# Queries 64 wide in 64x64 tiles, four-byte copies on ScalarE, and a new order of items

### What does this kernel compute?

```python
x = x + topk_attn(layernorm(x))            # 8 largest scores of each query
z = layernorm(x); h = rms(z, n1_w)
q = rms(heads(h @ wq.T), qn_w); k = rms(heads(h @ wk.T), kn_w); v = heads(h @ wv.T)
s = q @ k.T * 8 ** -0.5                    # causal, 16 heads
ao = softmax(s) @ v @ wo.T                 # first 32 columns set to 0
y = z + ao; xf = rms(y, n2_w)
x = x + y + weighted sum of two of four experts(xf)
```

### What does the change do?

- The queries are kept 64 wide, without zero blocks: `qst` halves, and the clearing of it goes.
- Queries are transposed as 64x64 tiles, row half to the same column half, so that the result needs no picking of blocks.
- The first score pass runs as pairs of matmuls on the two diagonal 64x64 tiles of the array, its mask too.
- Transposed keys and queries are copied from PSUM as four-byte words, two bf16 values in one, in one copy in place of two halves. All of `takeQ` and `takeQ2` is on ScalarE. ScalarE's `moreh` copies words too, and ScalarE copies the bf16 identity once at the start.
- SCHEDULE, order and banks, is another list (not shown beyond two lines).

```diff
-        "takeQ": "vvvv",
-        "takeQ2": "aavaaaav",
+        "takeQ": "aaaa",
+        "takeQ2": "aaaaaaaa",
...
-idle.0@7 lower.0 root.0 ln.0 ln.1 agg.0 ln.2 ln.3 agg.1 xn.0 root.1 fold.0@2 idle.1@0 idle.2@1 idle.3@3 xn.1 xT.0@4 xn.2 takefold.0 fold.1@6 takeX.0
+pads.0 ln.0 ln.1 takefold.0 root.0 root.1 idle.0@2 fold.0@4 agg.0 fold.1@2 ln.2 ln.3 idle.1@1 idle.2@4 idle.3@7 takefold.1 xT.0@1 takeX.0 takeq.0
...
-        qst = sb("qst", [P, PAIRS, NG, 2, 2, R], BF16)
+        qst = sb("qst", [P, PAIRS, NG, 2, R], BF16)
...
+        def words(ap):
+            return ap.bitcast(F32)
...
-            copy(kst[:, :, t * P:(t + 1) * P], bank_of("keyT", t).bitcast(BF16).rearrange("p (n k) -> p n k", n=PAIRS)).then_inc(side_signal("takeK", t), 1)
+            copy(words(kst[:, :, t * P:(t + 1) * P]), bank_of("keyT", t).rearrange("p (n k) -> p n k", n=PAIRS)).then_inc(side_signal("takeK", t), 1)
...
-            t4 = bank_of("qT", g).bitcast(BF16).rearrange("p (n x) -> p n x", n=PAIRS)
-            for a in range(2):
-                rr = slice(SLOT * a, SLOT * a + SLOT)
-                ins = copy(stack(g)[rr, :, SLOT * a:SLOT * a + SLOT], t4[rr, :, SLOT * a:SLOT * a + SLOT])
-            ins.then_inc(side_signal("takeQ", g), 1)
+            t4 = bank_of("qT", g)[:, 0:PAIRS * SLOT // 2].rearrange("p (n x) -> p n x", n=PAIRS)
+            copy(words(stack(g)), t4).then_inc(side_signal("takeQ", g), 1)
...
-            t5 = bank_of("qT2", n).bitcast(BF16)[:, 0:CH].rearrange("p (n a h i) -> p n a h i", n=4, h=2, a=2)
-            for a in range(2):
-                rr = slice(SLOT * a, SLOT * a + SLOT)
-                ins = copy(qst[rr, 4 * quad:4 * quad + 4, g, :, a, :], t5[rr, :, a])
-            ins.then_inc(side_signal("takeQ2", n), 1)
+            t5 = bank_of("qT2", n)[:, 0:4 * SLOT // 2].rearrange("p (n x) -> p n x", n=4)
+            copy(words(stack(g)[:, 4 * quad:4 * quad + 4, :]), t5).then_inc(side_signal("takeQ2", n), 1)
...
-            for a in range(2):
-                blocks = qst[SLOT * (1 - a):SLOT * (2 - a)].rearrange("p n g h a i -> p (n g) (h a i)")
-                v.memset(blocks[:, :, SLOT * a:SLOT * a + SLOT].bitcast(F32), 0.0).then_inc(queries_clear, 1)
...
+            def turn_queries(bank, g, pairs):
+
+                for i, p in enumerate(pairs):
+                    for a in range(2):
+                        rr, at = half_rows(a), AT[2] + SLOT * (2 * p + a)
+                        last = nc.tensor.transpose(bank.bitcast(BF16)[rr, i * SLOT:(i + 1) * SLOT], pad[rr, g, at:at + SLOT], identb[rr, rr])
+                return last
...
-                            last = mm(both[:, at:at + wdt], ql, kst[:, p + i, k0:k0 + wdt], start=True, stop=not diag)
-                            if diag:
-                                last = mm(both[:, at + wdt - 2 * P:at + wdt], identb[:], mask_q, start=False, stop=True)
+                            for rr in (half_rows(0), half_rows(1)):
+                                last = mm(both[rr, at:at + wdt], stack(g)[rr, p + i, :], kst[rr, p + i, k0:k0 + wdt], start=True, stop=not diag)
+                            for rr in (half_rows(0), half_rows(1)) if diag else ():
+                                last = mm(both[rr, at + wdt - 2 * P:at + wdt], identb[rr, rr], mask_q[rr], start=False, stop=True)
```

More of the change, by code:

```diff
@@ L165 @@
 SCHEDULE = """
-idle.0@7 lower.0 root.0 ln.0 ln.1 agg.0 ln.2 ln.3 agg.1 xn.0 root.1 fold.0@2 idle.1@0 idle.2@1 idle.3@3 xn.1 xT.0@4 xn.2 takefold.0 fold.1@6 takeX.0
-q.0@4 takefold.1 ln.4 ln.5 takeq.0 xn.3 xT.1@6 ln.6 ln.7 takeX.1 scores.0@2 agg.2 scores.1@0 root.2 top.0 q.1@1 choose.0 top.1 vo.0@3 takeq.1 choose.1
-negm.0 negm.1 xn.4 scores.2@4 xn.5 takevo.0 xn.6 xT.2@5 exp.0 xn.7 top.2 exp.1 scores.3@3 takeX.2 select.0 negm.2 select.1 choose.2 turn.0@6 turn.1@0
-bias.0 takeT.0 q.2@1 top.3 takeT.1 exp.2 choose.3 av.0@5 takeq.2 av.1@2 rden.0 negm.3 select.2 scores.4@6 rden.1 bias.1 x1.0 exp.3 x1.1 stats.0
@@ L170 @@
[L170 to L193, removed]
@@ L194 @@
-out.4 down.5@5 down.6@4 out.5 down.7@0 out.6 out.7
+pads.0 ln.0 ln.1 takefold.0 root.0 root.1 idle.0@2 fold.0@4 agg.0 fold.1@2 ln.2 ln.3 idle.1@1 idle.2@4 idle.3@7 takefold.1 xT.0@1 takeX.0 takeq.0
+agg.1 takeX.1 xn.0 xn.1 takeq.1 ln.4 ln.5 ln.6 ln.7 exp.0 q.0@5 exp.1 takevo.0 agg.2 xT.1@2 takeX.2 scores.0@5 scores.1@6 pads.1 root.2 exp.2 xn.2
+xn.3 xn.4 takeT.0 takeT.1 xn.5 q.1@0 vo.0@4 scores.2@2 top.0 xT.2@5 top.1 takeq.2 exp.3 exp.4 scores.3@3 turn.0@1 turn.1@6 choose.0 choose.1 takeT.2
+takeT.3 exp.5 q.2@7 takevo.1 av.0@4 av.1@1 takez.0 xn.6 values.0 negm.0 negm.1 xn.7 select.0 select.1 turn.2@2 scores.4@5 scores.5@0 scores.6@3 top.2
@@ new lines @@
+choose.2 top.3 select.2 turn.3@5 choose.3 vo.1@6 takekq.0 rden.0 rden.1 x1.0 x1.1 stats.0 stats.1 select.3 top.4 zT.0@5 av.2@7 av.3@0 z.0 kq.0@1
+choose.4 top.5 zc.0 choose.5 exp.6 top.6 v.0@2 select.4 select.5 negm.2 bias.0 nqk.0 negm.3 negm.4 takeV.0 takeT.4 takeT.5 rden.2 rden.3 choose.6
+x1.2 scores.7@5 zroot.0 x1.3 stats.2 stats.3 rms.0 turn.4@0 turn.5@3 av.4@0 av.5@2 zT.1@7 top.7 turn.6@3 z.1 kq.1@7 choose.7 zc.1 select.6 turn.7@5
+rms.1 av.6@0 av.7@7 rden.4 rden.5 zT.2@3 kq.2@1 v.1@4 v.2@2 exp.7 keyT.0@0 qT.0@1 keyT.1@3 keyT.2@6 select.7 keyT.3@7 m.0@0 x1.4 x1.5 qT.1@3 negm.5
@@ new lines @@
+takez.1 seed.0 bias.1 negm.6 takeT.6 rms.2 stats.4 stats.5 rms.3 z.2 rms.4 takekq.1 takeT.7 kn.0 rms.5 rms.6 r1.0 zT.3@2 hi.0 rden.6 seed.1 rms.7
+rms.8 rms.9 negm.7 mid.0 m.1@3 m.2@5 zroot.1 zroot.2 kq.3@0 v.3@7 lo.0 rden.7 zc.2 kn.1 x1.6 stats.6 more.0 x1.7 m.3@3 m.4@5 r1.1 qT2.0@2 stats.7
+takez.2 moreh.0 moreh.1 qT2.1@0 keyT.4@7 keyT.5@2 s2.0@3 m.5@0 z.3 hi.1 qT.2@2 s2.1@6 s2.2@4 m.6@2 takekq.2 v2.0@0 mid.1 rms.10 rms.11 takeV.1 more.1
+s2.3@6 qT2.2@1 m.7@4 v2.1 v2.2 v2.3 y.0 rms.12 m.8@2 rms.13 rms.14 qT.3@1 keyT.6@7 keyT.7@6 m.9@0 qT2.3@2 m.10@4 s2.4@2 m.11@6 s2.5@0 m.12@4 takeK.0
@@ new lines @@
+seed.2 takeQ.0 takeK.1 takeV.2 zc.3 mr.0 r1.2 mr.1 takeK.2 mr.2 rms.15 more.2 s2.6@2 m.13@6 m.14@0 takeK.3 rms.16 takeQ.1 v2.4@2 v2.5 mr.3 s2.7@3
+m.15@5 hi.2 qT2.4@7 m.16@3 qT2.5@1 v2.6 lower.0 v2.7 takez.3 rms.17 rms.18 rms.19 s2.8@5 mid.2 m.17@0 mr.4 mr.5 s2.9@3 y.1 takekq.3 back.0@7 m.18@5
+r1.3 moreh.2 moreh.3 m.19@0 takeV.3 s2.10@2 back.1@4 mr.6 s2.11@5 pads.2 pads.3 v2.8@7 v2.9 s2.12@2 m.20@5 m.21@0 qT2.6@4 s2.13@2 v2.10 lo.1 seed.3
+takeQ2.0 takeQ2.1 s2.14@4 takeK.4 takeK.5 v2.11 v2.12 e2.0 s2.15@1 s2.16@5 s2.17@3 more.3 takeQ.2 v2.13 v2.14 v2.15 s2.18@1 hi.3 zroot.3 e2.1 e2.2
@@ new lines @@
+qT2.7@5 s2.19@3 aoT.0@7 v2.16@0 v2.17 mid.3 s2.20@3 s2.21@6 s2.22@1 mr.7 kn.2 sums.0 mr.8 mr.9 e2.3 mr.10 mr.11 mr.12 mr.13 mr.14 takeQ2.2 mr.15
+v2.18 v2.19 mr.16 takeQ.3 v2.20 s2.23@5 sums.1 proj.0@7 takeK.6 takeK.7 s2.24@1 s2.25@3 takeQ2.3 v2.21 mr.17 inverse.0 v2.22 v2.23 e2.4 e2.5 e2.6
+e2.7 s2.26@6 s2.27@1 v2.24 v2.25 mr.18 takeQ2.4 takeQ2.5 e2.8 s2.28@3 s2.29@5 xfT.0@7 most.0 heads.0 v2.26 v2.27 v2.28 v2.29 back.2@3 gate.0@6 e2.9
+inverse.1 mr.19 e2.10 e2.11 e2.12 heads.1 hb.0@2 hb.1@1 back.3@4 mr.20 mr.21 y.2 sums.2 x2.0 x2.1 x2.2 sums.3 logits.0 logits.1 lo.2 logits.2
@@ new lines @@
+logits.3 takeQ2.6 hb.2@6 hb.3@0 hb.4@7 e2.13 e2.14 aoT.1@3 e2.15 e2.16 e2.17 e2.18 e2.19 hb.5@6 hb.6@5 hb.7@2 inverse.2 most.1 takeA.0 logits.4
+inverse.3 takeQ2.7 kn.3 proj.1@3 hb.8@4 hb.9@1 hb.10@0 hb.11@6 hb.12@3 hb.13@2 hb.14@5 heads.2 heads.3 silu.0 win.0 win.1 x2.3 x2.4 win.2 silu.1
+most.2 most.3 root.3 base.0 base.1 x2.5 lo.3 e2.20 e2.21 e2.22 e2.23 e2.24 xfT.1@7 e2.25 e2.26 e2.27 e2.28 e2.29 takeF.0 most.4 act.0 act.1 act.2
+act.3 down.0@4 down.1@6 hb.15@1 glu.0 weights.0 weights.1 win.3 win.4 weights.2 weights.3 weights.4 weights.5 glu.1 weights.6 logits.5 logits.6
@@ new lines @@
+gate.1@0 hb.16@2 act.4 most.5 most.6 hb.17@3 most.7 weights.7 weights.8 logits.7 logits.8 logits.9 takeA.1 act.5 down.2@5 act.6 act.7 act.8 hb.18@0
+hb.19@1 hb.20@7 act.9 act.10 act.11 out.0 out.1 weights.9 weights.10 win.5 win.6 out.2 silu.2 gtanh.0 act.12 takeF.1 out.3 act.13 act.14 act.15
+act.16 gtanh.1 act.17 act.18 act.19 act.20 act.21 act.22 act.23 act.24 weights.11 down.3@4 hb.21@3 act.25 hb.22@2 hb.23@1 hb.24@5 hb.25@4 act.26
+hb.26@0 weights.12 weights.13 win.7 win.8 win.9 hb.27@2 hb.28@6 hb.29@4 act.27 act.28 weights.14 weights.15 silu.3 weights.16 glu.2 root.4 act.29
@@ L195 @@
+down.4@0 root.5 weights.17 glu.3 out.4 out.5 out.6 out.7 down.5@5 down.6@1 down.7@3
 """
@@ L261, in build @@
         ident = sb("ident", [P, P])
+        seedb = sb("seedb", [P, P], BF16)
         identb = sb("identb", [P, P], BF16)
@@ L358, in build @@
         pads_clear = sem("pads_clear")
-        queries_clear = sem("queries_clear")
         values_clear = sem("values_clear")
@@ L368, in build @@
         idle_ready = sem("idle_ready")
+        identb_ready = sem("identb_ready")
         xT_done = sem("xT_done")
@@ L520, in low_parts, with more_high, half_rows @@
             eng.tensor_tensor(part(g, 2, 1), k4[:, 2], part(g, 2, 5), ALU.subtract).then_inc(side_signal("lo", g), 1)
```

(51 more changed lines are left out.)

### Where does the old version spend its time?

One profiled execution on the slowest core, in us unless ns is written; L12 is line 12 of the kernel. 1 busy time (PEld: TensorE's weight loads), 2 busy tenths in 40 slices (PEclk: granted clock), 3 DMA queues, 4 the chain that ended last, 5 costly groups with the idle time before them and its releaser, 6 DMA issues.

```text
span 102.3 us, 3003 instructions; the slowest of 8 cores (101.4 to 102.3 us)
## 1 busy us (share of the span) xinstructions
PE 94.6 (92%) x1122; PEld 72.0 (70%) x1122; DVE 84.9 (83%) x264; ACT 70.2 (69%) x156; POOL 33.0 (32%) x98
## 2 busy tenths in 40 slices
PE   6998999999899988888979999999999999999990
PEld 6995855567799987746853575444446778999990
DVE  4576999999999999999999989999943532868871
ACT  1324683370998999996699597437789999885450
POOL 6154189835250681653444410011005020020000
PEclk9999999999999999999999999999999999999999
DMA  2929987000000000000000000000000000000000
GB/s 47 227 66 269 271 308 282 10 0 0 13 0 6 16 0 13 0 0 6 0 3 0 0 6 0 0 6 0 0 6 0 0 6 10 0 0 0 6 29 26
DMA packets 2383, 4.18 MB, mean 41 GB/s; under 512 B 320, under 2 KB 1856, under 8 KB 2368
## 3 DMA queue, kind: packets, MB, share of 16 engines
q1 hardware_dynamic: 1936, 3.64, 12.1%
q10 hardware_dynamic: 432, 0.34, 1.3%
HBM read 3.72 MB, written 0.13 MB: 38 GB/s over the span
## 4 chain that ended last, share of the span: by engine, by line
PE 52%; DVE 28%; ACT 9%; issue 7%; DVEq 0%
PE ps L1287 9%; PE ps L1254 9%; PE ps L1223 5%; PE ps L1239 5%; PE ps L1117 5%; PE ps L1155 4%; DVE mx L911 3%; PE ps L1297 3%; DVE repl L839 3%; PE ps L1073 3%; ACT pt L785 3%; DVE psel L847 3%; DVE m L833 2%; DVE tmp L495 2%; DVE qst L545 2%
## 5 line engine op out<-in xcount | busy, mean ns | idle before, releaser
L911 DVE TENSOR_REDUCE mx<-ps 128x1 f32<-128x768 f32 (+3 forms) x22 | 23.9, 1118 | 1.4 <-PE ps L1225 1.3
L785 ACT ACTIVATE pt<-ps 128x512 f32<-128x512 f32 (+3 forms) x30 | 19.3, 684 | 4.2 <-PE ps L1244 3.0
L1223 PE MATMUL ps<-kst,qst 128*128 128x512 bf16 (+1 forms) x48 | 13.2, 346 | 1.4 <-DVE qst L545 0.5
L1254 PE MATMUL ps<-pt,vg 128*32 128x128 f32 (+3 forms) x240 | 11.4, 301 | 0.0
L727 ACT ACTIVATE prob<-ps,negm 128x128 f32<-128x128 f32 (+7 forms) x8 | 5.8, 742 | 6.3 <-DVE repl L839 6.3
L1239 PEld LDWEIGHTS ps<-qst,kst 64*128 64x128 bf16 x240 | 5.4, 94 | 6.0 <-DVE mx L911 2.1
L1155 PE MATMUL ps<-xT,qT 128*128 128x512 f32 (+3 forms) x24 | 9.1, 501 | 0.5 <-ACT qT L714 0.4
L1170 PEld LDWEIGHTS ps<-vo,pselT 128*128 128x128 f32 x72 | 8.6, 191 | 1.0 <-issue 0.6
L1170 PE MATMUL ps<-vo,pselT 128*128 128x129 f32 x72 | 9.2, 277 | 0.0
L652 POOL CAST pad<-mx 128x8 bf16<-128x8 f32 x8 | 2.0, 251 | 21.1 <-DVE mx L911 21.1
L1239 PE MATMUL ps<-qst,kst 64*128 64x64 bf16 (+3 forms) x240 | 8.2, 196 | 0.3
(11 more groups left out here) (169 smaller groups left out, 221.4 us busy)
## 6 DMA issues: line engine op xcount, KB each, us to landing
w<-in_wts SPq DMA_DIRECT2D x1, 1024.0 KB, 11.6
w<-in_wts SPq DMA_DIRECT2D x1, 962.0 KB, 9.6
xq<-in_xp SPq DMA_DIRECT2D x1, 640.0 KB, 7.0
xs<-in_x SPq DMA_DIRECT2D x2, 128.0 KB, 3.4
xs<-in_x SPq DMA_DIRECT2D x1, 256.0 KB, 5.7
cst<-in_place SPq DMA_DIRECT2D x1, 160.0 KB, 9.5
w<-in_wqkvo ACTq DMA_DIRECT2D x1, 132.0 KB, 3.1
w<-in_wqkvo ACTq DMA_DIRECT2D x1, 128.0 KB, 4.1
```

The lines of the kernel that those rows point to most:

```text
L785: nc.scalar.activation(pt[:, n % NPT, :, :, 0:wdt], two("s2", n, 2 * CH).rearrange("p (a n q) -> p a n q", a=2, n=4)[:, :, :, 0:wdt], ACT. ...
L911: v.tensor_reduce(mx[:, g, p:p + np_], two("m", n, np_ * keys).rearrange("p (n k) -> p n k", n=np_), AX_X, ALU.max, negate=True).then_inc( ...
L1223: last = mm(both[:, at:at + wdt], ql, kst[:, p + i, k0:k0 + wdt], start=True, stop=not diag)
L1254: last = mm(bank[32 * i:32 * i + 32, :, at:at + half], vg[:, kb, 4 * quad + i, :], pt[:, n % NPT, :, i, 0:half], start=first, stop=final)
```

### How long did it take before?

| | before |
|---|---|
| time, median of 3 runs | 104.03 us (103.98 to 104.16) |
| span of the profiled execution, slowest core | 102.3 us |
| spans of the 8 cores | 101.4 to 102.3 us |
| granted TensorE clock | 1.000 on every core |
| TensorE busy | 94.6 us (92%) |
| VectorE busy | 84.9 us (83%) |
| ScalarE busy | 70.2 us (69%) |
| GpSimd busy | 33.0 us (32%) |
| chain that ended last | PE 52%, DVE 28%, ACT 9%, issue 7% |

### What was predicted before the run?

VectorE was taken to bound the kernel from a fifth to two thirds of the span, TensorE after that. Half of VectorE's 4.6 us was to reach the end: 104.0 - 2.3 = 101.7 us, range 100.0 to 103.9.

### Faster or slower?

Faster: a run takes 1.5% less time than it did.

| | after |
|---|---|
| time, median of 4 runs | 102.54 us (102.25 to 103.97) |
| time before beside it | 104.00 us (103.88 to 104.16) |
| ratio | 0.985, 95% interval 0.983 to 0.987 |
| profiled execution | 102.77 us, span 101.0 us |
| spans of the 8 cores | 98.9 to 101.0 us |

The kernel is 1.5 us faster.

What follows compares the result with a forecast made beforehand.

Steps and rivals of the forecast that it cites:

- VectorE is full in the middle, and loses 4.6 us of query copies there: From a fifth to two thirds of the span: eight block copies (3.4 us) and two later query copies (1.2 us) leave VectorE.
- ScalarE pays little for it: ScalarE's copies: key copies save 3.5 us, later query copies fall from 4.4 to 2.1, moved ones cost 1.5; 4.3 us less.
- Half of VectorE's 4.6 us reaches the end: Whole kernel: 2.3 us of VectorE's relief shortens the time, since TensorE limits the later stretch.
- The new order may give or take a microsecond: New list of items: an uncertainty of a microsecond either way on the forecast time.
- Pairs of 64x64 tiles take what one matmul took: First score pass on TensorE: twice the matmuls, but the array halves overlap, so a pair takes a single matmul's time.
- feared 107 us: First score pass: diagonal tiles run in turn, its 10.6 us doubles, half reaches the path; any slower result had chance 0.16.

### Why was the prediction right in direction and half again too large?

The time fell from 104.0 to 102.5 us, 1.5 us where 2.3 us was forecast; 102.5 us lies in the forecast range of 100.0 to 103.9 us. The main cause of the gain is that two parallel chains of PSUM copies both became shorter: one through the copies of transposed queries, of which VectorE made 4.6 us, and one through ScalarE's copies of transposed keys. With the new code and the old order of items the kernel took 102.46 us. With the query copies alone put back on VectorE it took 103.77 us, with the key copies alone put back to two-byte values 103.84 us, and with both put back 104.01 us, which is the time before. So the direction came out right partly by luck: the forecast counted the shorter key copies as worth nothing at the end, and without them there was no gain.

**VectorE is full in the middle, and loses 4.6 us of query copies there: right in the main.** VectorE's busy time fell by 6.1 us; the 4.6 us of copies and the 1.8 us of clearing the query blocks at the start make 6.4 us. Two readings were off. One of the two later copies (0.59 us) started at 80.22 us, after VectorE had been idle for 2.67 us, so 4.0 us and not 4.6 us lay in the full stretch. And four halves at ScalarE's 0.37 us would be 1.5 us; the 1.2 us is right because VectorE's own took 0.29 us each. With these copies put back in the old order, the chain of waits ran through them at 52.2 to 53.6 us and at 59.4 to 60.2 us. How much of the 1.3 us that this cost is VectorE's is not shown, since ScalarE too was busy for 1.5 us more.

**"ScalarE pays little for it", for taking over the query copies: the step that failed.** Its sizes were right: 0.58 us estimated for a key copy and 0.60 us measured, 0.37 for 0.37 us and 0.26 for 0.27 us. But the prediction booked ScalarE's saving, 4.3 us in sum, as slack and let VectorE's relief alone reach the end. With eight key copies of 1.02 us in place of 0.60 us, and all else as in the new kernel, the time was 104.54 us, 2.0 us more; TensorE waited for these copies in two places for 1.5 us, and the chain ran through them. ScalarE was only 69% busy over the span, but the trace of the kernel before already has its copies in the chain of waits of core 3, the slowest, and VectorE's behind them (start, duration, piece):

```profile
50.93 0.37 ACT qst L555
...
52.09 1.35 ACT kst L531 x2
...
60.35 0.42 DVE qst L545
```

Had the change left the key copies as they were, nearly nothing would have been gained: 103.84 us with the old order of items.

**Half of VectorE's 4.6 us reaches the end: too large.** In the old order the query copies alone are worth 1.31 us, 28% of the 4.6 us, and that only beside short key copies; the copies' joint worth is 1.55 us. In the stage from the first scores to the experts the change as made gives 2.7 us on core 3: 1.5 us from the code (42.85 to 41.31 us) and 1.1 us more with the new order (to 40.18 us). That 2.3 us comes near the stage's 2.7 us is in part luck, as the stage's gain comes from the key copies and the new order too. What was also missed is what the time makes of it.

**The new order may give or take a microsecond: it did both.** It gives the 1.1 us in that stage. But with it the first score pass starts later, at 43.94 us on core 3 against 42.93 us with the new code and the old order, and the cores spread more: their first scores start between 42.92 and 44.10 us, and at 45.01 us on the core whose clock fell, against 42.56 to 43.23 us. The spread is there without a fallen clock too: in the two other runs of 102.25 and 102.32 us the spans of the cores go from 98.8 to 100.5 us, where those of the new code with the old order, in its profiled run, go from 99.8 to 100.5 us. The time is that of the slowest core, and in the end 102.54 us with the new order and 102.46 us with the old one are the same. Since the new code with the old order has the early start, it is the order that delays it; which item of it does so was not tried.

**Pairs of 64x64 tiles take what one matmul took: right.** The first scores of two heads over 1024 keys need 0.46 us from their first matmul to their mask, 0.43 us before, where one after the other would be about 0.85 us. The feared 107 us did not come. The sixteen 64x64 transposes of a query group pass in 0.27 us, where twenty-four of 128x128 took 1.56 us before, 65 ns each and 0.52 us for the eight of a query group. But with the tiles kept and both kinds of copies put back the kernel took 104.01 us: beside long copies TensorE's relief is worth nothing. Beside short ones it was not measured by itself.

### What carries over to other kernels?

An engine at 69% can be on the critical chain in just the stretch that matters. Before a saving is booked as slack, ask for each consumer which of its two producers comes last, and by how much; if they are close, shortening one alone gives almost nothing, and shortening both gives about the smaller of the two gains. Test such a pair by undoing each alone and both together: losses that do not add are a sign of parallel chains. And judge a new order of work by all cores: what it wins in one stage can be lost on the slowest core in the stage ahead of it.

### What did the runs show that was not expected?

- ScalarE's copy of bf16 values as f32 words takes 0.60 us for 1024 values a partition against 1.01 us as bf16: here it costs by the element and not by the byte.
- Two matmuls on the diagonal 64x64 tiles overlap fully although both write the same PSUM bank, in different partitions. The Trainium skill, page "TensorEngine Tiling (Array Packing)", section "Gotcha 1: PSUM Pressure", says that different row tiles cannot access the same bank at once; by that rule the first scores of two heads over 1024 keys would take about 0.85 us (an estimate, from 0.21 us for each matmul of 512 columns), and the 0.46 us measured here decides against it for this pair of tiles.
- The clock of one core fell to a mean of 0.83 between 6 and 13 us, that is, to 1.2 GHz for a part of it, after TensorE had sat idle for 1.78 us in a stretch with short work around it. Core 3 of the same profile, which waited 0.73 us at that place, stayed at 1.00. The low clock cost core 5 some 1.6 us there: the same work took it 4.91 us where core 3 took 3.29 us.
- With the query copies back on VectorE, at other places in the new order, the new kernel took 112.01 us and the old code 113.98 us, 9.5 us above the new kernel and 10.0 us above the old one, more than five times what the whole change is worth. Places and copies were not tested apart, and the granted clock fell in these runs too.
